# A second feed-forward whose output bias goes to the residual once, by VectorE, and not to each token tile by TensorE

## What was changed

After the first block's hidden chunks, TensorE makes one product of ones and `b2` in bank 7, which lays the bias on all 128 partitions. VectorE adds it to all 16 tiles of `x` in one instruction, reading the bank 16 times over. The product with `b2` per token tile is gone, and the last product with `f2` ends each tile. The counter `x_added` is one ahead of before, and the fourth tile, the first to use bank 7 again, waits for the bias addition. The wait for the last three loads moves from behind the second block's hidden chunks to behind the first's.

```diff
         @block.tensor
...
+                if tb == 0:
+                    pe.wait_ge(load, 16 * 3)
+                    pe.matmul(ps[:, 7, 0:H], core.ones[0:1, :], b2[0:1, :], start=True, stop=True).then_inc(bias_p, 1)
                 if tb >= 1:
-                    pe.wait_ge(load, 16 * 3)
                     pe.wait_ge(act_r, tb * MC2)
                     for j in range(4):
                         t = 4 * (tb - 1) + j
-                        if t >= 4:
-                            pe.wait_ge(x_added, t - 3)
+                        if t >= 3:
+                            pe.wait_ge(x_added, t - 2)
                         o = ps[:, 4 + t % 4, 0:H]
                         for c in range(IC2):
                             pe.matmul(o, y[:, t, c * P:(c + 1) * P], op[:, c, :], start=(c == 0), stop=False)
                         for m in range(MC2):
-                            pe.matmul(o, hid[:, (tb - 1) % 2, m, j * P:(j + 1) * P], f2[:, m, :], start=False, stop=False)
-                        pe.matmul(o, core.ones[0:1, :], b2[0:1, :], start=False, stop=True).then_inc(out_p, 1)
+                            last = pe.matmul(o, hid[:, (tb - 1) % 2, m, j * P:(j + 1) * P], f2[:, m, :], start=False, stop=(m == MC2 - 1))
+                        last.then_inc(out_p, 1)
...
         @block.vector
         def _(dve):
+            dve.wait_ge(bias_p, 1)
+            dve.tensor_tensor(core.x[:], ps[:, 7, 0:H].unsqueeze(1).broadcast_to([P, NT, H]), core.x[:], ALU.add).then_inc(x_added, 1)
+            dve.wait_ge(x_added, 1)
             for t in range(NT):
                 dve.wait_ge(out_p, t + 1)
                 dve.tensor_tensor(core.x[:, t, :], ps[:, 4 + t % 4, 0:H], core.x[:, t, :], ALU.add).then_inc(x_added, 1)
```

More of the change, by code:

```diff
@@ L1827, in mlp2 @@
         hid = ph.sb("hid", [P, 2, MC2, BANK])
-        load_up, load, up, act_r, out_p, x_added = (ph.sem(n) for n in ("load_up", "load", "up", "act", "out", "x"))
+        load_up, load, up, act_r, bias_p, out_p, x_added = (ph.sem(n) for n in ("load_up", "load", "up", "act", "bias", "out", "x"))
         block = ph.block()
```

## The computation

```python
yf = y.reshape(b, l, D_INNER)                       # D_INNER = 512, from the scan
yf = yf * jax.nn.silu(z)
yf = yf * jax.lax.rsqrt((yf * yf).mean(-1, keepdims=True) + EPS) * norm_w
mamba_out = yf @ out_proj_w.T                       # 512 -> 256
mlp = jax.nn.gelu(h @ fc1_w.T + fc1_b, approximate=True) @ fc2_w.T + fc2_b   # 256 -> 1024 -> 256
return mamba_out + mlp + residual
```

## Where the time went without the edit

| what | value |
|---|---|
| time, median of 3 (lowest, highest) | 4793.93 us (4793.14, 4810.0) |
| the profiled execution's time | 4783.35 us |
| its span | 4781.6 us |
| TensorE busy in the span | 4103.1 us (86%) |
| VectorE busy in the span | 2333.8 us (49%) |
| ScalarE busy in the span | 1674.0 us (35%) |
| first and last product of `mlp2` start | 2197.57 us, 2351.0 us |

### One profiled run, no edit

One profiled execution on the slowest core, in us unless ns is written; L12 is line 12 of the kernel. 1 busy time (PEld: TensorE's weight loads), 2 busy tenths in 40 slices (PEclk: granted clock), 3 DMA queues, 4 the chain that ended last, 5 costly groups with the idle time before them and its releaser, 6 DMA issues. The chain is left out here.

```text
span 4781.6 us, 104546 instructions
## 1 busy us (share of the span) xinstructions
PE 4103.1 (86%) x45120; PEld 2471.8 (52%) x45120; DVE 2333.8 (49%) x4105; ACT 1674.0 (35%) x2632; POOL 1300.2 (27%) x1755
## 2 busy tenths in 40 slices
PE   7789759999965867778899779999999999999869
PEld 3333645555542733445645546655555665556546
DVE  5942244444453233342132256666666666666541
ACT  2057222112120102323111145555555555655432
POOL 2000110000015051220000045555554555555412
PEclk9689759999986985888899879998999999989879
DMA  1000000000020520000100000000000000000000
GB/s 46 1 1 2 28 25 1 10 10 1 10 95 27 172 78 17 0 0 23 54 0 0 5 10 8 9 9 9 9 9 8 10 8 8 8 8 8 6 14 18
DMA packets 37963, 91.85 MB, mean 19 GB/s; under 512 B 6992, under 2 KB 27251, under 8 KB 33998
## 3 DMA queue, kind: packets, MB, share of 16 engines
q1 hardware_dynamic: 27150, 69.45, 4.3%
q0 software_dynamic: 6144, 11.62, 0.8%
q10 hardware_dynamic: 4224, 4.19, 0.3%
HBM read 69.96 MB, written 20.45 MB: 19 GB/s over the span
## 5 line engine op out<-in xcount | busy, mean ns | idle before, releaser
L2498 PE MATMUL ps<-h_normT,h_w 128*128 128x512 f32 (+1 forms) x1008 | 446.0, 549 | 69.8 <-DVE h_xx L3086 62.7
L3020 DVE SCALAR_TENSOR_TENSOR h_cv<-h_raw,h_cw,h_cv 128x1023 f32<-128x1023 f32 (+2 forms) x288 | 385.4, 1339 | 19.8 <-ACT h_cv L2847 18.8
L3164 DVE SCALAR_TENSOR_TENSOR h_st<-h_st,d_gcs,ps 128x64 f32<-128x64 f32 x448 | 122.7, 274 | 402.6 <-PE ps L2795 402.4
L2395 POOL TENSOR_TENSOR h_gm<-h_gm,h_tmp 128x15 f32<-128x15 f32 (+7 forms) x480 | 268.7, 560 | 37.6
L2846 ACT ACTIVATE h_raw<-ps 128x512 f32<-128x512 f32 x192 | 114.1, 594 | 460.0 <-PE ps L2498 459.2
L2498 PEld LDWEIGHTS ps<-h_normT,h_w 128*128 128x128 f32 x1008 | 173.0, 199 | 175.1 <-issue 157.6
L837 PE MATMUL ps<-a_probT,a_v 128*128 128x512 f32 x512 | 227.8, 604 | 0.9 <-DVE a_probT L975 0.9
L1960 PE MATMUL ps<-h_normT,e_wgu 128*128 128x512 f32 (+1 forms) x448 | 203.8, 598 | 3.3 <-DMA e_wd<-in_e_wd 2.7
L2394 POOL TENSOR_TENSOR h_tmp<-h_gm 128x15 f32<-128x15 f32 (+7 forms) x480 | 185.1, 386 | 64.4 <-DVE h_gm L3073 29.3
L1124 POOL MEMSET r_zero<- 128x2048 f32 x1 | 1.8, 1804 | 727.2 <-POOLq L54 727.2
L2795 PEld LDWEIGHTS ps<-h_st,h_mT 64*64 64x64 f32 x1792 | 91.7, 135 | 199.9 <-issue 194.8
(11 more groups left out here) (537 smaller groups left out, 9513.9 us busy)
## 6 DMA issues: line engine op xcount, KB each, us to landing
m_wgu<-in_m_wgu SPq DMA_DIRECT2D x8, 1408.0 KB
h_w<-in_d_w SPq DMA_DIRECT2D x48, 128.0 KB
m_wd<-in_m_wd SPq DMA_DIRECT2D x8, 704.0 KB
m_rows_in<-r_zero SPq DMA_DIRECT2D x4, 1024.0 KB
e_xe<-m_rows_in SPq DMA_DIRECT2D x8, 512.0 KB
m_rows_out<-e_y ACTq DMA_DIRECT2D x8, 512.0 KB
e_wgu<-in_e_wgu SPq DMA_DIRECT2D x1, 3520.0 KB
a_t_raw<-in_t_w SPq DMA_DIRECT2D x4, 768.0 KB
```

Source lines behind the costliest of these rows:

```text
L2395: c.link(pool.tensor_tensor(target, target, part, ALU.subtract))
L2498: last = pe.matmul(ps[:, PROJ[m], lo:hi], w[:, kind, k, :], hT[:, k, b * S + tb * BANK + lo:b * S + tb * BANK + hi], start=(k == 0), stop= ...
L3020: dve.scalar_tensor_tensor(out=d, in0=raw[:, kind, 0:S - back], scalar=tap(pr, kind, TAPS3 - 1 - back), in1=d, op0=ALU.mult, op1=ALU.add). ...
```

## Forecast, written ahead of the run

The prediction took TensorE to bound the stage: 15 x 0.63 = 9.5 us of bias products leave, the added work and earlier wait cost nothing, so 4793.93 - 9.5 = 4784.4 us, range 4776 to 4796 us.

## Timing with the edit

About level: a run takes 0.43% less time than it did.

| what | before | after |
|---|---|---|
| median of 11 executions each (lowest, highest) | 4793.14 us (4784.69, 4821.51) | 4775.24 us (4759.4, 4783.74) |
| ratio after to before, 95% interval | | 0.9957 (0.9942 to 0.9973) |
| span of the profiled execution | 4781.6 us | 4768.5 us |
| TensorE busy in the span | 4103.1 us | 4072.2 us |
| first product of `mlp2` to the end of the next barrier | 154.93 us | 142.81 us |

The account below looks back on a forecast made before the run.

Parts of the forecast that it names:

- TensorE bounds the stage: From 2203.5 us to the last tile TensorE is busy 28.50 of 28.50 and 119.33 of 120.00 us; removed work shortens the stage.
- One bias product holds TensorE 0.63 us: In each 6.01 us output tile, the bias product takes 0.63 us; 15 of sixteen gone remove 9.5 us.
- The added addition hides: VectorE's wide bias addition, estimated at 4.5 us, runs behind the first block's chunks while VectorE is idle, delaying nothing.
- The earlier wait for the loads is free: Waiting for the loads after the first block's chunks costs nothing, since `b2` arrives roughly halfway along that stretch.
- the forecast way to a slower time: Load wait amid hidden chunks stalls TensorE, its clock falls to 1.2 GHz, 28.50 us take twice as long: 4813 us.
- Nothing else changes, so the stage is the sum: The rest of the program stays the same, so the whole gains only the stage's 9.5 us, or 0.2%.

Follow-up runs that it names:

- the stage alone: Old and changed kernels each cut to the load of `x`, the third layer's mixer with its layer norm, and the store: 574.18 us old, 560.72 us changed.

## Review

### Why the prediction missed

It forecast 4784.4 us, 9.5 us less than before, in a range from 4776 to 4796 us; measured were 4775.24 us, a ratio of 0.9957 (0.9942 to 0.9973) or 20.6 us. The direction was right, the size was not.

**TensorE bounds the stage: right.** It stayed busy 28.30 of 28.30 us and 110.92 of 112.09 us after the change, at full clock, and the stage, from its first product to the end of its barrier, fell from 154.93 to 142.81 us, 12.1 us.

**One bias product holds TensorE 0.63 us: mis-sized, and this is the step that failed first.** It was read from the start of the bias product to the start of the next tile's first product. A tile with it takes 6.01 us, one without it 5.18 us: it cost 0.83 us. A product of 128 rows and 256 columns runs as two passes of 0.216 us, with its weights loaded 0.22 us ahead, under the product before, in the changed kernel's output tiles. The bias product had one row, and its weight load was not started ahead: TensorE's weight loads stood idle 0.33 us when the products passed from 128 rows to one, and 0.33 us when they passed back. Part of that lies ahead of the bias product and part behind the start of the next, outside the stretch that was read. The experiments show it is the passage and not the product: written on 128 rows, with zeros in 127, the same bias cost 0.43 us a tile (period 5.61 us) and the stage alone, 574.18 us with one row, took 568.23; with two one-row products in a row the second cost only 0.43 us more (period 6.44 us). What holds the weight load back at such a passage, no run shows. The Trainium skill, "TensorE: Matmul & The Clock Gate", section "Step-by-step: what each phase is for", says that the engine pulls weight loads ahead of running products when their row groups don't conflict or when they go to the background buffer; the trace agrees for products of the same rows (0.22 us ahead) and shows that it didn't happen at a change between 128 rows and one. The same page of the Trainium skill, section "LDWEIGHTS (loading the stationary operand)", says that a load of 32 rows takes the same time as one of 128, as its columns count: the trace nearly agrees, 182 ns with one row and 190 with 128.

The sum with the right price: 16 x 0.83 less one product of about 0.8 that stays is 12.5 us, against 12.1 measured in the stage. The trace of the kernel before held part of it: its first output tile, with no bias product ahead, had 1.72 us from the first `op` product to the first `f2` product (2227.87 to 2229.59), the second tile, behind a bias product, 1.83.

**The added addition hides: right.** 4.42 us measured against 4.5 estimated, over 14.76 us before the first tile's addition. **The earlier wait for the loads is free: right.** TensorE passed from the hidden products to the bias product with no wait for a load, and the forecast way to a slower time, a fall of the clock after such a wait, didn't come: the granted clock of the stretch was 1.00.

**Nothing else changes, so the stage is the sum: not borne out.** The main cause of the measured gain is the stage, 12.1 us of about 20. The change gained more than that in all three comparisons of the whole programs: 20.6 us in the first, 24 and 25 in two more. The rest goes with the clock that TensorE was granted over the program: 0.8824 against 0.8806 and 0.8822 against 0.8801 on average in the two later comparisons. Among their executions with the same granted clock the changed program is 12.7 us shorter (standard error 2.7), which is the stage's gain again. The old program with the bias on 128 rows, 6.0 us shorter in its stage, came out 5 us shorter as a whole at an unchanged clock. The 13 us that the last mixer seems to lose between the first traces of the old and the changed program can't be put down to the change: the old program itself shows 1901.58 us in one execution and 1888.12 us in another. Through what the changed program gets the higher mean clock is not shown. The two controls that kept the old number of matrix instructions, the bias on 128 rows and the changed kernel with its one bias product repeated sixteen times, had no gain beyond the stage; whether the 30 fewer instructions of the changed program matter, or its larger shift of the later stages, was not tested.

With the right price alone the sum would have been 4793.93 - 12.5 = 4781.4 us, inside the stated range. The measured 4775.24 us lie 0.8 us under its lower end, and that takes the part beyond the stage. The range had its centre in the wrong place and too little room below it for what the clock does to a whole run: executions of the old program alone spread from 4772 to 4791 us.

### What to carry to other kernels

Price a small product by the period of the stream with it and without it, not by the gap to the next start: here one product of one row between products of 128 also uncovered two weight loads. Where it can't be taken out, padding it to its neighbours' rows with zeros gave back half of its price here (5.61 us a tile against 6.01, with 5.18 for none). And when a change in one stage is worth less than the spread of the whole, time that stage alone, and compare whole runs at equal granted clock, before a difference in an untouched stage is believed.

### What was not expected of the hardware

TensorE's clock fell during a run of one-row products, although the engine had no idle time. The changed kernel's one bias product was written sixteen times over, back to back. Its 32 passes began at 0.216 us a pass, behind hidden products at 2.4 GHz; part of the way through a pass took 0.427 us and a weight load 333 ns instead of 182, the granted clock over the 11.50 us was 0.61, and TensorE was busy in all of them. This is one trace; the twelve executions of this program took 1.4 us more than the old one by their ratio, 1.0003 (0.9988 to 1.0017), where some 5 to 6 us less would follow at full clock (15 more products at 0.43 us, on a stage 12.1 us shorter). The clock rose again some 5 us into the products of 128 rows that followed, as this timeline of their weight loads shows:

```profile
2231.63 0.50 PEld L1848 LDWEIGHTS ps<-h_normT,p_f 128*128 128x128 f32 x2 [0.65 <-issue]
...
2236.07 0.34 PEld L1848 LDWEIGHTS ps<-h_normT,p_f 128*128 128x128 f32 x1 [0.52 <-issue]
2236.69 0.19 PEld L1848 LDWEIGHTS ps<-h_normT,p_f 128*128 128x128 f32 x1 [0.29 <-issue]
2237.12 0.19 PEld L1848 LDWEIGHTS ps<-h_normT,p_f 128*128 128x128 f32 x1 [0.24 <-issue]
```

Single one-row products between tiles of full-row products did not do this: the granted clock of the old kernel's output tiles was 1.00.
